# A transformer-and-Mamba block on one core: ScalarE's Silu for conv, z and MLP, dt made tile by tile, the rms norm folded into the layer norm, late ffn2 buffers, and output stores waited for in the next batch

## Chip, cores and metric

One core of a Trainium2 chip runs the whole program. The metric is the device time of one execution in microseconds (us); smaller is better. Engines: PE is TensorE (matrix products and transposes), DVE is VectorE, ACT is ScalarE, POOL is GpSimd, SP is SyncE, which issues the DMA transfers here. PEclk is the TensorE clock that the chip granted (1.00 is 2.4 GHz, 0.50 is 1.2 GHz).

## What is computed

For x of shape (16, 1024, 256), in fp32, four residual blocks, each fed with a layer norm of x:

```python
x = x + attn(_layernorm(x))      # 16 heads of 16, rope, causal softmax
x = x + ffn(_layernorm(x))       # fp6 block quantization of x and W (blocks of 32), x @ W.T + bias
x = x + block_b(_layernorm(x))   # below
x = x + ffn(_layernorm(x))       # "ffn2"

def block_b(x):                  # the input is already layer-normed: call it U
    x = x + mamba_mixer(rmsnorm(x))
    x = x + silu(rmsnorm(x) @ mlp_w1.T) @ mlp_w2.T
    return x

def rmsnorm(x): return x * rsqrt(mean(x * x) + EPS)

def mamba_mixer(x):
    xp, z = split(x @ in_proj_w.T)             # 512 channels each
    xc = silu(causal_conv4(xp) + conv_b)
    x_dbl = xc @ x_proj_w.T                    # dt_rank 16, B 16, C 16
    dt = softplus(x_dbl[..., :16] @ dt_proj_w.T + dt_proj_b)
    # scan over time, 512 channels x 16 states:
    # h = h * exp(dt * A) + (dt * xc) * B ;  y = sum_s h * C
    y = (y + xc * D) * silu(z)
    return y @ out_proj_w.T
```

## The kernel before

The program first loads and prepares the weights, runs the "front" of batch 0 (layer norm, Q, K and V, rope, and their split into bf16 pieces), and then loops over 16 batches of 1024 tokens. In the loop each engine has its own instruction list, written out in order by hand, and the engines meet through counting semaphores (`S("name")`); an instruction that waits holds everything behind it on its engine. At the end of each batch all engines meet in a barrier that also clears the semaphores. Tiles are 128 tokens or 128 channels (`NT = 8` token tiles, `ND = 4` channel tiles of the mixer); a half (`th`) is 512 tokens. PSUM has 8 banks of 512 fp32 columns. Nearly all of SBUF's working space is one `arena` that the stages share by hand-placed views.

A batch goes through these stages:

1. Attention: scores twice (once for the row maxima, which DVE reduces, once transposed for ACT's Exp), products with V, projection, `add_tiles(0, ...)` into X.
2. ffn1: layer norm, `quantize` on DVE, POOL's scaling, transposes (`turn`), product, `add_tiles(1, ...)`, which also takes the tile statistics of X and their variance.
3. Head of the mixer: `layer_norm(1, ...)` writes U; `squares` on ACT sums U's squares; POOL's `rms_power` makes the factor; `rms_rows` on DVE scales U; `turn(2, ...)` transposes; `in_proj` (16 units, 8 of xp and then 8 of z), the convolution (one tap on ACT, three on DVE), Silu, `x_proj`, then dt: product with `dtw`, softplus, as relu(v) + ln(1 + exp(-|v|)): Abs, Exp and Ln on ACT, relu on DVE, the sum on DVE or POOL (`times_u`, `dta`).
4. Scan: 64 units (`n`), each with two Exp on ACT (L751), POOL's product dt*u*B (L610), two scans on DVE (L1029), the product with C on DVE or POOL, and sums on PE.
5. MLP (`NMLP = 24` units), with the front of the next batch woven in (`FRONT_AT`); the two products of the MLP stand on L1331 and L1148.
6. ffn2: as ffn1, then the stores of X.

Silu before is x/2 * (1 + tanh(x/2)): the halves are put into the weights once at the start, ACT makes the Tanh (`tanh_c`, `tanh_z`, and L776 in the MLP), and DVE a product with one more term (`silu_c` L939, `silu_z` L945, L1054). Of the 8 halves of z, four are made ahead of dt and four behind it, since `TZ` and the banks have no room for more.

SP issues the DMAs. `front_transfers` writes the pieces of Q and K to a DRAM scratch (`store_pieces`, four times 12 transfers of 64 KB) and reads them back in the layout of the next batch's attention (`stack`, 2 bytes an element). The K rows of heads 8 to 15 (`HIGH`) lie where ffn2's buffers are, so they come last, once ffn2's transposes have read these buffers. Then come the four stores of X, 256 KB each, and the end of SP's list for the batch:

```python
sp.wait_ge(S("stack"), 16 * N_STACK)
sp.wait_ge(S("mrow"), 16 * PIECES * NG)
sp.wait_ge(S("out"), 16 * NT // 2)
```

## Time and profile before

| | us |
|---|---|
| three runs | 10166.09, 10169.27, 10170.76 |
| median | 10169.27 |
| the profiled execution's own time | 10163.77 |
| its span, first to last instruction | 10162.2 |
| mean granted TensorE clock | 0.898 |
| PE busy in the span | 7850.3 |
| DVE busy | 7748.1 |
| POOL busy | 4341.6 |
| ACT busy | 4313.8 |

The span is the time of all 16 batches, the weight preparation and the first front included. An engine's busy time is summed over stages that have different limits, so a share says little of what decides in a given stage. Matmul ends are modelled. The trace is of one execution; the runs beside it were timed without a profile.

### The profile page before, as it was taken

To read this page: it belongs to the slowest core of one execution; us is meant where nothing else is said; L and a number is where in the kernel's file an instruction comes from. 1 tells how busy PE (TensorE), PEld (TensorE's weight loads), DVE (VectorE), ACT (ScalarE), POOL (GpSimd) and SP (SyncE) were. 2 spreads that over 40 slices of the span, in tenths; PEclk is the share of its full clock that TensorE was granted. 3 is DMA by queue.
4 is the path that set the end of the run, shared out by engine and by line. 5 is a ranking of instruction groups with operands and counts; after the bars stand their busy time and mean duration, and the time that the engine had idled before them with its cause. 6 is when DMAs were issued, how large, how long until landed. Compare 5 with 4: busy or idle time off the path is not lost. (4 is left out here: it accounts for less than half of the span.)

```text
span 10162.2 us, 98876 instructions
## 1 busy us (share of the span) xinstructions
PE 7850.3 (77%) x31796; PEld 3765.7 (37%) x31796; DVE 7748.1 (76%) x12326; ACT 4313.8 (42%) x8247; POOL 4341.6 (43%) x2663
## 2 busy tenths in 40 slices
PE   5777787787877878777877878778787787777877
PEld 2343343433434334343343434334343243433434
DVE  5786877779687786876868778787787877868777
ACT  2534535254342543525435253352534535345352
POOL 1451714518154271532716336162361724517145
PEclk8898988989888898888989889898898988989889
DMA  3010020200202002020020200102011020200202
GB/s 76 1 40 12 5 47 1 50 1 9 43 0 50 1 9 43 0 51 1 14 38 0 51 1 21 30 0 51 1 29 23 0 51 1 41 11 5 47 0 50
DMA packets 248157, 229.92 MB, mean 23 GB/s; under 512 B 22918, under 2 KB 207494, under 8 KB 247446
## 3 DMA queue, kind: packets, MB, share of 16 engines
q1 hardware_dynamic: 247644, 223.49, 11.1%
q8 instruction: 272, 4.46, 0.2%
q14 instruction: 241, 1.97, 0.1%
HBM read 151.60 MB, written 70.25 MB: 22 GB/s over the span
## 5 line engine op out<-in xcount | busy, mean ns | idle before, releaser
L610 POOL TENSOR_TENSOR arena<-arena 128x1024 f32<-128x1024 f32 x1024 | 2436.6, 2390 | 1322.8 <-DVE arena L989 868.2
L751 ACT ACTIVATE PS<-arena,Aneg 128x512 f32<-128x512 f32 x2048 | 1410.5, 691 | 1627.9 <-DVE XNT L1029 883.3
L675 ACT ACTIVATE arena<-PS 128x512 f32<-128x512 f32 (+3 forms) x3072 | 1292.6, 507 | 888.6 <-PE PS L1192 882.1
L897 DVE TENSOR_REDUCE pm<-PS 128x1 f32<-128x512 f32 (+3 forms) x2048 | 1136.9, 583 | 448.5 <-PE PS L1172 296.2
L1169 PE MATMUL PS<-arena 96*128 96x512 bf16 (+3 forms) x3072 | 1110.8, 382 | 304.9 <-PEq L1389 195.1
L572 POOL TENSOR_SCALAR_AFFINE_SELECT arena<-arena 128x512 f32<-128x512 f32 x512 | 326.3, 637 | 2250.2 <-ACT arena L675 2250.2
L1306 PE MATMUL PS<-XNT,identf 128*128 128x512 f32 x2048 | 1009.1, 617 | 319.4 <-POOL XNT L593 319.4
L1306 PE MATMUL PS<-arena,identf 128*128 128x512 f32 x2048 | 1027.9, 626 | 161.9 <-DVE arena L1005 161.9
L1192 PE MATMUL PS<-arena 99*128 99x512 bf16 (+3 forms) x3072 | 889.1, 331 | 2.6
L1131 PE MATMUL PS<-identf,arena 128*128 128x128 f32 x1280 | 269.8, 371 | 787.0 <-POOL arena L562 672.1
L1291 PE MATMUL PS<-arena,sel 96*128 96x512 bf16 x1664 | 513.5, 391 | 391.1 <-DVE arena L1005 321.3
L657 ACT ACTIVATE XNT<-PS 128x512 f32<-128x512 f32 x320 | 184.4, 597 | 1363.8 <-PE PS L1131 1363.7
L1029 DVE TENSOR_TENSOR_SCAN arena<-PS,arena 128x512 f32<-128x512 f32 x512 | 596.5, 1206 | 134.7 <-POOL arena L610 131.1
L1204 PE MATMUL PS<-arena 128*32 128x512 f32 (+3 forms) x6144 | 651.2, 497 | 40.4 <-ACT arena L682 35.7
L1169 PEld LDWEIGHTS PS<-arena 96*128 96x128 bf16 x3072 | 312.7, 102 | 989.2 <-DVE pm L897 551.7
L1029 DVE TENSOR_TENSOR_SCAN arena<-PS,hlast,arena 128x512 f32<-128x512 f32 x512 | 626.8, 1265 | 32.0 <-POOL arena L610 21.8
L1306 PEld LDWEIGHTS PS<-XNT,identf 128*128 128x128 f32 x2048 | 373.3, 191 | 736.0 <-POOL XNT L593 438.0
L1306 PEld LDWEIGHTS PS<-arena,identf 128*128 128x128 f32 x2048 | 388.6, 197 | 667.5 <-issue 331.6
L1029 DVE TENSOR_TENSOR_SCAN XNT<-PS,hlast,arena 128x512 f32<-128x512 f32 x512 | 627.5, 1267 | 0.0
L593 POOL TENSOR_TENSOR XNT<-XNT,arena 128x1024 f32<-128x1024 f32 x256 | 601.9, 2351 | 48.1 <-ACT arena L765 30.1
L1029 DVE TENSOR_TENSOR_SCAN XNT<-PS,arena 128x512 f32<-128x512 f32 x512 | 596.7, 1206 | 33.1 <-POOL arena L610 28.8
L1005 DVE TENSOR_TENSOR arena<-arena,PS 128x1024 f32<-128x1024 f32 x512 | 613.1, 1197 | 0.0
(140 smaller groups left out, 13277.9 us busy)
## 6 DMA issues: line engine op xcount, KB each, us to landing
pieces_scratch<-arena SPq DMA_DIRECT2D x816, 64.0 KB
arena<-pieces_scratch SPq DMA_DIRECT2D x17, 1536.0 KB
arena<-in_x SPq DMA_DIRECT2D x17, 1024.0 KB, 6.1
U<-in_x SPq DMA_DIRECT2D x17, 1024.0 KB, 5.5
arena<-pieces_scratch SPq DMA_DIRECT2D x17, 1024.0 KB
arena<-pieces_scratch SPq DMA_DIRECT2D x34, 512.0 KB
out<-X SPq DMA_DIRECT2D x64, 256.0 KB, 12.1
arena<-pieces_scratch SPq DMA_DIRECT2D x34, 384.0 KB
```

Of the source, the lines that this page charges most:

```text
L593: nc.gpsimd.tensor_tensor(hs, hs, CB[:, POOL_SG.index(ksg)], ALU.mult).then_inc(S("hP"), 1)
L610: nc.gpsimd.tensor_tensor(DB[:, n % 2], DTU[:, j, half(th)].unsqueeze(1).to_broadcast([P, SP2, TH]), BB[:, SP2 * sg:SP2 * (sg + 1), :], AL ...
L675: A(PT[s % len(PT)][:, hh, 0:w], bank(t_bank(n))[:, 0:w], ACT.Exp, scale=DH ** -0.5)\
L751: A(bank(da_bank(m)), DT[:, j, half(th)], ACT.Exp, scale=Aneg[:, j, SP2 * sg + ss:SP2 * sg + ss + 1]).then_inc(S("dA"), 1)
L897: V_.tensor_reduce(out=dst, in_=bank(u % 3)[:, 0:w], op=ALU.max, axis=AX.X, negate=True).then_inc(S("red"), 1)
L1005: V_.tensor_tensor(hs, hs, PS[:, c_bank(0):c_bank(0) + SP2, :], ALU.mult)\
L1029: V_.tensor_tensor_scan(HS[n % len(HS)][:, ss, :], bank(da_bank(m)), DB[:, n % 2, ss, :], hlast[:, j, s:s + 1] if th else 0.0, ALU.mult, A ...
L1169: ins = MM(bank(u % 3)[:, 0:w], QS[0:SR, h, tile(i)], KS[0:SR, h, c * TH:c * TH + w], start=True, stop=not diag)
L1192: MM(bank(t_bank(n))[:, 0:w], KS[0:SR + PIECES, h, tile(j)], QS[0:SR + PIECES, h, q0:q0 + w], start=True, stop=True).then_inc(S("ST"), 1)
L1204: ins = MM(PS[VW * hh:VW * (hh + 1), 6, TH - w:TH], V[:, j, g * HG + hh, :], PT[s % len(PT)][:, hh, 0:w], start=j == 0, stop=s == last_of[oc])
L1291: ins = MM(bank(c_bank(ss)), sel[:, DS + SP2 * sg + ss, :], BCP[:, half(th)], start=True, stop=True)
L1306: ins = MM(bank(4 + jt % 2), identf[:, :], HS[k % len(HS)][:, ss, :], start=False, stop=sg == NSG - 1 and ss == SP2 - 1)
```

## The change

- Silu is ACT's own function for the conv output, z and the MLP; DVE's products with the Tanh and the halving of the weights are gone.
- `x_proj` takes both halves of tokens of one channel tile at a time, and is put between units of `in_proj`; all 8 halves of z are made ahead of dt.
- dt is made one 128x512 tile at a time: Abs of tile n, Exp of tile n-1 and Ln of tile n-2 follow each other on ACT (before: Exp and Ln over four tiles at once). A semaphore `dte` is new, `dtl` counts tiles.
- The first rms norm is folded into the layer norm: with variance v, U's mean square is v/(v+eps), so `rms` comes from v by one power, and `joint_rows` makes the rms-normed rows straight from X. U itself is written behind them.
- The quantizer reuses its source as its last buffer, and all four buffers of ffn2 lie at `LATE` places from 26624 up, clear of K. K is therefore read back for all heads at once, its first half early; nothing of the stack waits for ffn2 any more.
- The stores count on a semaphore of their own, `landed`, which the barrier doesn't clear; SP waits for them at the start of the next batch, and DVE waits for `x_free` before it writes X again. One block after the loop waits for the last stores.

```diff
@@ -147,13 +148,13 @@
...
+        LATE = ((26624, 27136, 27648, 28160), (28672, 29184, 30736, 31248),
+                (31760, 29696, 27648, 28160), (32272, 30208, 30736, 31248))
...
-            if f == 1 and p < NT // 4:
-                return view((12288 + 512 * p, 13312 + 512 * p, 14336, 14848, 15360)[n], 512)
-            return view(20480 * f + 2048 * n + 512 * p, 512)
+            return view(LATE[p][n] if f else 2048 * n + 512 * p, 512)
...
@@ -483,21 +476,22 @@
...
-            ones_rows(sp, LOW)
-            stack(sp, 1, LOW, half(0))
+            ones_rows(sp, ALL)
+            stack(sp, 1, ALL, half(0))
             store_pieces(sp, 2)
             store_pieces(sp, 3)
             sp.wait_ge(S("pcd"), N_PCD * NT // 2)
-            stack(sp, 1, LOW, half(1))
+            stack(sp, 1, ALL, half(1))
             if in_loop:
                 sp.wait_ge(S("pj"), NT * 3)
-            stack(sp, 0, slice(0, H), slice(0, T))
-            if in_loop:
-                sp.wait_ge(S("te_done"), 4 * NT // 2 + NT // 4)
-            ones_rows(sp, HIGH)
-            stack(sp, 1, HIGH, slice(0, T))
+            stack(sp, 0, ALL, slice(0, T))
+
+        N_OUT = 16 * NT // 2
 
         def sync_program(sp, b, next_b):
+            sp.wait_ge(landed, N_OUT)
+            sp.sem_clear(landed)
+            sp.sem_inc(S("x_free"), 1)
...
@@ -513,11 +507,10 @@
...
                 sp.dma_start(ov[bass.ds(b, 1)].squeeze(0)[:, 2 * p:2 * p + 2, :], X[:, 2 * p:2 * p + 2, :])\
-                  .then_inc(S("out"), 16)
+                  .then_inc(landed, 16)
             sp.wait_ge(S("x_loaded"), 16)
             sp.wait_ge(S("stack"), 16 * N_STACK)
             sp.wait_ge(S("mrow"), 16 * PIECES * NG)
-            sp.wait_ge(S("out"), 16 * NT // 2)
...
@@ -546,9 +539,15 @@
...
+            def joint_power(th):
+
+                pool.wait_ge(S("var"), NTH + th + 1)
+                nc.gpsimd.tensor_tensor(rms[:, tiles(th)], vr[:, tiles(th)], mhalf[:, tiles(th)], ALU.pow)\
+                  .then_inc(S("rm"), 1)
...
@@ -682,19 +681,11 @@
...
-            squares(0, "xn", NT)
             evacuate(2)
 
-            def tanh_z(k):
-                act.wait_ge(S("ip"), ND * NTH + k + 1)
-                if k >= 2:
-                    act.wait_ge(S("z"), k - 1)
-                A(TZ[:, k % 2, :], bank(z_bank(k)), ACT.Tanh).then_inc(S("tz"), 1)
-
-            def tanh_c(m):
+            def silu_c(m):
                 act.wait_ge(S("convd"), m + 1)
-                A(TC[:, m, :], XC[:, m, :], ACT.Tanh).then_inc(S("tc"), 1)
+                A(XC[:, m, :], XC[:, m, :], ACT.Silu).then_inc(S("xc"), 1)
...
@@ -706,24 +697,22 @@
...
-                    tanh_c(m - 1)
-            tanh_z(0)
-            tanh_z(1)
-            tanh_c(ND - 1)
-            tanh_z(2)
-            tanh_z(3)
+                    silu_c(m - 1)
+            def silu_z(k):
+                m, th = divmod(k, NTH)
+                act.wait_ge(S("ip"), ND * NTH + k + 1)
+                A(Z[:, m, half(th)], bank(k % 4), ACT.Silu).then_inc(S("z"), 1)
+
+            for k in range(3):
+                silu_z(k)
+            silu_c(ND - 1)
+            silu_z(3)
             for th in range(NTH):
-                act.wait_ge(S("xpr"), th + 1)
+                act.wait_ge(S("xpr"), ND)
                 A(DTR[0:DR, half(th)], bank(4 + th)[SR:SR + DR, :], ACT.Copy)
                 A(BCP[:, half(th)], bank(4 + th)[0:SR, :], ACT.Copy).then_inc(S("bca"), 1)
-            for n in range(ND * NTH):
-                th, j = divmod(n, ND)
-                act.wait_ge(S("dtp"), n + 1)
-                A(DT[:, j, half(th)], bank(DT_BANK[n]), ACT.Abs, bias=dtb[:, j:j + 1]).then_inc(S("dab"), 1)
-
-                if j == ND - 1:
-                    act.wait_ge(S("dab"), ND * (th + 1))
-                    own.did(A(DT[:, :, half(th)], DT[:, :, half(th)], ACT.Exp, scale=-1.0))
...
@@ -732,12 +721,22 @@
...
-            spread_b(0)
-            for th in range(NTH):
-                own.wait(own.n - NTH + 1 + th)
-                A(DT[:, :, half(th)], DT[:, :, half(th)], ACT.Ln, bias=1.0).then_inc(S("dtl"), 1)
-            for k in range(4, ND * NTH):
-                tanh_z(k)
+            def dt_tile(n):
+                th, j = divmod(n, ND)
+                return DT[:, j, half(th)]
+
+            for n in range(ND * NTH + 2):
+                if n < ND * NTH:
+                    act.wait_ge(S("dtp"), n + 1)
+                    A(dt_tile(n), bank(DT_BANK[n]), ACT.Abs, bias=dtb[:, n % ND:n % ND + 1]).then_inc(S("dab"), 1)
+                if 1 <= n <= ND * NTH:
+                    act.wait_ge(S("dab"), n)
+                    A(dt_tile(n - 1), dt_tile(n - 1), ACT.Exp, scale=-1.0).then_inc(S("dte"), 1)
+                if n >= 2:
+                    act.wait_ge(S("dte"), n - 1)
+                    A(dt_tile(n - 2), dt_tile(n - 2), ACT.Ln, bias=1.0).then_inc(S("dtl"), 1)
+                if n == 3:
+                    spread_b(0)
...
@@ -745,7 +744,7 @@
...
                     if m < SP2:
-                        act.wait_ge(S("z"), 5 + m)
+                        act.wait_ge(S("drl"), ND)
...
@@ -765,15 +764,14 @@
...
+                    th, f = divmod(n, NF)
                     act.wait_ge(S("h1"), n + 1)
-                    if n >= 2:
-                        act.wait_ge(S("hm"), n - 1)
-                    A(TM[:, n % 2, :], bank(n % MB), ACT.Tanh).then_inc(S("th"), 1)
+                    A(HM[:, f, half(th)], bank(n % MB), ACT.Silu).then_inc(S("hm"), 1)
...
@@ -786,12 +784,14 @@
...
+            if joint:
+                V_.tensor_scalar(vr[:, which], mv[:, which, 1], 1.0 + RMS_EPS, RMS_EPS * LN_EPS, ALU.mult, ALU.add)
             V_.tensor_scalar(ve[:, which], mv[:, which, 1], LN_EPS, None, ALU.add).then_inc(S(ready), 1)
...
@@ -881,10 +881,17 @@
...
+            def joint_rows(th):
+
+                dve.wait_ge(S("rm"), th + 1)
                 for i in range(NT)[tiles(th)]:
-                    V_.tensor_scalar(RM[k][i], U[:, i, :], rms[:, i:i + 1], None, ALU.mult).then_inc(S("R"), 1)
+                    V_.tensor_scalar(RM[0][i], X[:, i, :], mv[:, i, 0:1], rms[:, i:i + 1],
+                                     ALU.subtract, ALU.mult).then_inc(S("R"), 1)
...
@@ -1049,12 +1038,8 @@
...
-                    th, f = divmod(n, NF)
-                    dve.wait_ge(S("th"), n + 1)
-                    V_.scalar_tensor_tensor(out=HM[:, f, half(th)], in0=TM[:, n % 2, :], scalar=1.0,
-                                            in1=bank(n % MB), op0=ALU.add, op1=ALU.mult).then_inc(S("hm"), 1)
                     if n == NORM_AT:
-                        rms_rows(1, 1)
+                        rms_rows(1)
...
@@ -1073,7 +1058,8 @@
...
-            dve.wait_ge(S("pcd"), N_PCD * NT // 2)
+            dve.wait_ge(S("p3"), NT)
+            dve.wait_ge(S("q"), NT // 2 + NT // 4)
...
@@ -1224,29 +1210,25 @@
...
-            for n in range(ND * NTH + 4):
-                if n >= 4:
-                    pe.wait_ge(S("xp"), n - 3)
-                in_proj(n)
-            for th in range(NTH):
-                for j in range(ND):
-                    pe.wait_ge(S("xc"), j + 1)
+            def x_proj(j):
+                pe.wait_ge(S("xc"), j + 1)
+                for th in range(NTH):
                     ins = MM(bank(4 + th)[0:SR + DR, :], xpw[:, j, :], XC[:, j, half(th)], start=j == 0, stop=j == ND - 1)
                 ins.then_inc(S("xpr"), 1)
-            for n in range(ND * NTH):
-                th, j = divmod(n, ND)
-                pe.wait_ge(S("bca"), th + 1)
-                if n == 2:
-                    pe.wait_ge(S("z"), 4)
-                if n >= 6:
-                    pe.wait_ge(S("dab"), n - 5)
-                    pe.wait_ge(S("drl"), n - 5)
-                MM(bank(DT_BANK[n]), dtw[:, tile(j)], DTR[0:DR, half(th)], start=True, stop=True)\
-                    .then_inc(S("dtp"), 1)
+
+            for n in range(2 * ND * NTH):
+                if n >= 4:
+                    pe.wait_ge(S("xp"), min(n - 3, ND * NTH))
+                if n >= ND * NTH + 4:
+                    pe.wait_ge(S("z"), n - ND * NTH - 3)
+                in_proj(n)
+                for j in range(ND):
+                    if n == X_AT[j]:
+                        x_proj(j)
...
@@ -1255,14 +1237,22 @@
...
+            for n in range(ND * NTH):
+                th, j = divmod(n, ND)
+                pe.wait_ge(S("bca"), th + 1)
+                if n < 4:
+                    pe.wait_ge(S("z"), 5 + n)
+                if n == 4:
+                    pe.wait_ge(S("bc"), NTH)
+                if n >= 6:
+                    pe.wait_ge(S("drl"), n - 5)
+                MM(bank(DT_BANK[n]), dtw[:, tile(j)], DTR[0:DR, half(th)], start=True, stop=True)\
+                    .then_inc(S("dtp"), 1)
+                if n == 1:
+                    pe.wait_ge(S("bc"), NTH)
+                    spread_b(0)
+            spread_b(1)
...
@@ -1387,6 +1378,12 @@
                 block.tensor(tensor_program)
 
             nc.all_engine_barrier(sems_to_clear=range(nums[0], nums[-1] + 1))
+
+        with nc.Block() as block:
+            @block.sync
+            def _(sp):
+                sp.wait_ge(landed, N_OUT)
+        nc.all_engine_barrier()
 
 
 # ---- launch: one core; inputs and outputs as the reference has them ----
```

In three places of the program the order on an engine changes. The first is ACT's list around dt, before; L722 is Abs, L726 Exp, L733 a copy of B (`spread_b`), L738 Ln, L693 the Tanh of z, and L751 the first Exp of the scan:

```order
L718 ACTIVATE arena<-PS 96x512
L722 ACTIVATE arena<-PS,dtb 128x512 [waits dtp] x4
L726 ACTIVATE arena<-arena 128x4x512 [waits dab]
L722 ACTIVATE arena<-PS,dtb 128x512 [waits dtp] x4
L726 ACTIVATE arena<-arena 128x4x512 [waits dab]
L733 ACTIVATE arena<-PS 128x1024 [waits Bg]
L738 ACT_TABLE_LOAD
L738 ACTIVATE arena<-arena 128x4x512 [waits dve_own] x2
```

Now, from the first Abs on (L731 Abs, L734 Exp, L737 Ln, L722 the copy of B):

```order
L731 ACTIVATE arena<-PS,dtb 128x512 [waits dtp] x2
L734 ACT_TABLE_LOAD
L734 ACTIVATE arena<-arena 128x512 [waits dab]
L731 ACTIVATE arena<-PS,dtb 128x512 [waits dtp]
L734 ACTIVATE arena<-arena 128x512 [waits dab]
L737 ACT_TABLE_LOAD
L737 ACTIVATE arena<-arena 128x512 [waits dte]
L731 ACTIVATE arena<-PS,dtb 128x512 [waits dtp]
L734 ACT_TABLE_LOAD
L734 ACTIVATE arena<-arena 128x512 [waits dab]
L737 ACT_TABLE_LOAD
L737 ACTIVATE arena<-arena 128x512 [waits dte]
```

The pattern load, Exp, load, Ln goes on to the last tile: ACT's list has 7 loads on L734 and 7 on L737, then one on L750 ahead of the scan's first Exp, one on L688 ahead of the first Silu of the conv, one on L774 ahead of the first Silu of the MLP, and one on L665 at the head of the loop: 18 in a batch. Before there are two, on L738 and L693.

The second place is PE's list between the last units of `in_proj` for xp and dt. Before, after 12 units of `in_proj` (L1227; four more follow dt), comes all of `x_proj` (L1238) and then the dt products (L1248):

```order
L1227 MATMUL PS<-XNT,ipw 128x512 [waits te_done,xp]
L1227 MATMUL PS<-XNT,ipw 128x512
L1238 MATMUL PS<-arena,xpw 112x512 [waits xc] x8
L1248 MATMUL PS<-arena,dtw 128x512 [waits bca] x2
L1248 MATMUL PS<-arena,dtw 128x512 [waits z,bca]
L1248 MATMUL PS<-arena,dtw 128x512 [waits bca] x3
L1248 MATMUL PS<-arena,dtw 128x512 [waits drl,dab,bca] x2
```

Now `in_proj` is L1213, `x_proj` L1220 and dt L1249; these rows stand behind the 11th unit of `in_proj`, and three more units of z, with the same waits as the last of them, stand between these and the dt rows:

```order
L1220 MATMUL PS<-arena,xpw 112x512 [waits xc]
L1220 MATMUL PS<-arena,xpw 112x512
L1213 MATMUL PS<-XNT,ipw 128x512 [waits te_done,xp]
L1213 MATMUL PS<-XNT,ipw 128x512
L1220 MATMUL PS<-arena,xpw 112x512 [waits xc]
L1220 MATMUL PS<-arena,xpw 112x512
L1213 MATMUL PS<-XNT,ipw 128x512 [waits te_done,z,xp]
L1213 MATMUL PS<-XNT,ipw 128x512
```

So four more units of `in_proj` stand ahead of dt, and `x_proj` is no longer in one piece behind the last Silu of the conv.

The third place is the end of SP's list for a batch. Before (L466 reads pieces back, as rows x heads x tokens; L474 the rows of ones; L515 the stores):

```order
L466 DMA arena<-pieces_scratch 48x8x512 [waits pcd]
L466 DMA arena<-pieces_scratch 32x8x512
L466 DMA arena<-pieces_scratch 16x8x512
L466 DMA arena<-pieces_scratch 48x16x1024 [waits pj]
L466 DMA arena<-pieces_scratch 32x16x1024
L466 DMA arena<-pieces_scratch 16x16x1024
L474 DMA arena<-in_ones 3x4096 [waits te_done]
L466 DMA arena<-pieces_scratch 48x8x1024
L466 DMA arena<-pieces_scratch 32x8x1024
L466 DMA arena<-pieces_scratch 16x8x1024
L515 ISA [waits x1]
L515 DMA out<-X 128x2x256
```

Now the same stretch:

```order
L459 DMA arena<-pieces_scratch 48x16x512 [waits pcd]
L459 DMA arena<-pieces_scratch 32x16x512
L459 DMA arena<-pieces_scratch 16x16x512
L459 DMA arena<-pieces_scratch 48x16x1024 [waits pj]
L459 DMA arena<-pieces_scratch 32x16x1024
L459 DMA arena<-pieces_scratch 16x16x1024
L509 ISA [waits x1]
L509 DMA out<-X 128x2x256
```

The last group of K is gone from here: half of it now goes with the first half of K, which is read back earlier in the MLP, and half with the rows at the top. The last row of SP's list for the batch waited for `mrow,out,stack,x_loaded` and now waits for `mrow,stack,x_loaded`; SP's first row in the batch now waits for `out_landed`.

## Rows read from the trace of the kernel before

**Rows 1.** The page, busy time and share of the span by engine.
```profile
PE 7850.3 (77%) x31796; PEld 3765.7 (37%) x31796; DVE 7748.1 (76%) x12326; ACT 4313.8 (42%) x8247; POOL 4341.6 (43%) x2663
```

**Rows 2.** Waits of the whole execution (engine, line, releaser: total us, times, longest).
```profile
PE PS L1169 <- PEq L1389: 195.1, 15, 13.5
...
SPq L520 <- DMA out<-X: 156.0, 16, 10.2
```

**Rows 3.** Timeline, end of the second batch (start, us, engine, line, what, count, [idle before]).
```profile
1364.21 2.98 SPq L466 DMA_DIRECT2D arena<-pieces_scratch  x6
...
1374.46 4.25 SPq L466 DMA_DIRECT2D arena<-pieces_scratch  x3
...
1388.34 7.25 SPq L515 DMA_DIRECT2D out<-X  x4
...
1394.63 0.42 DVE L854 TENSOR_TENSOR X<-X,PS 128x256 f32<-128x256 f32 x1 [0.44 <-PE PS L1148]
1407.24 1.28 ACT L666 ACTIVATE arena<-identf,Dcol 128x128 f32<-128x128 f32 x4 [16.04 <-PEq L1389]
```

**Rows 4.** Windows of that stretch (us, engines' busy time, then PEclk, DMA share, GB/s).
```profile
1364.00:1370.00 6.00, 1.12 (x4) 0.72 (x4) 5.66 (x13) 0.60 (x1) 1.05 (x1) 0.52 0.87 151
1370.00:1390.00 20.00, 8.37 (x27) 6.64 (x28) 17.46 (x42) 1.00 (x2) 6.86 (x5) 0.59 1.09 149
1390.00:1402.00 12.00, 4.59 (x19) 3.62 (x17) 1.69 (x4) 0.79 (x2) 0.00 (x0) 0.78 1.07 184
1402.00:1406.00 4.00, 0.00 (x0) 0.00 (x0) 0.00 (x0) 0.00 (x0) 0.00 (x0) 0.50 0.36 127
```

**Rows 5.** Timeline, head of the mixer in the third batch.
```profile
1597.59 2.83 DVE L799 TENSOR_SCALAR U<-X,mv,rstd 128x256 f32<-128x256 f32 x8
...
1601.32 1.14 DVE L887 TENSOR_SCALAR arena<-U,rms 128x256 f32<-128x256 f32 x4 [0.90 <-POOL rms L553]
...
1605.62 21.25 PE L1227 MATMUL PS<-XNT,ipw 128*128 128x512 f32 x48
...
1611.65 7.76 DVE L952 SCALAR_TENSOR_TENSOR arena<-arena,convw 128x1024 f32<-128x1024 f32 x6 [7.63 <-ACT arena L706]
...
1619.33 1.22 DVE L939 SCALAR_TENSOR_TENSOR arena<-arena 128x1024 f32<-128x1024 f32 x1
...
1629.39 1.06 ACT L697 ACTIVATE arena<-arena 128x1024 f32<-128x1024 f32 x1 [2.94 <-DVE arena L952]
...
1632.87 4.54 PE L1238 MATMUL PS<-arena,xpw 128*112 128x512 f32 x10 [1.22 <-DVE arena L939]
...
1638.55 1.50 ACT L722 ACTIVATE arena<-PS,dtb 128x512 f32<-128x512 f32 x2
```

**Rows 6.** ACT's timeline between dt and the scan, third batch.
```profile
1650.79 1.02 ACT L733 ACTIVATE arena<-PS 128x1024 f32<-128x1024 f32 x1
1651.83 1.28 ACT L738 ACT_TABLE_LOAD   x1
1653.12 3.71 ACT L738 ACTIVATE arena<-arena 128x2048 f32<-128x2048 f32 x2
...
1660.65 1.29 ACT L751 ACTIVATE PS<-arena,Aneg 128x512 f32<-128x512 f32 x2
```

**Rows 7.** The same two moments of the second batch.
```profile
975.15 1.14 DVE L887 TENSOR_SCALAR arena<-U,rms 128x256 f32<-128x256 f32 x4 [0.90 <-POOL rms L553]
...
1036.23 1.29 ACT L751 ACTIVATE PS<-arena,Aneg 128x512 f32<-128x512 f32 x2
```

**Rows 8.** ACT's groups by line and shape (count, busy us, mean ns, idle before).
```profile
L722 ACT ACTIVATE arena<-PS,dtb 128x512 f32<-128x512 f32 x128 | 86.8, 683 | 41.4 <-PE PS L1248 39.2
...
L726 ACT ACTIVATE arena<-arena 128x2048 f32<-128x2048 f32 x32 | 61.1, 1910 | 1.0
```

**Rows 9.** MLP of the second batch, timeline and window (columns as above).
```profile
1281.00 6.49 DVE L799 TENSOR_SCALAR arena<-arena,mv,rstd 128x256 f32<-128x256 f32 x8
...
1286.00:1362.00 76.00, 75.65 (x288) 50.66 (x286) 43.81 (x85) 17.09 (x32) 17.57 (x18) 0.98 0.25 64
```

130 lines of the change are left out of this document (54 added, 76 removed), and 4 rows, old and new, of the table names.

## The prediction

> **What bounds the kernel now.** I read the shares first [rows 1]: PE is busy 77% and DVE 76% of the span, ACT and POOL 43% and 42%. No engine decides everywhere, so each edit must be priced in its own stage. The list of waits shows where all engines stand still together: PE waits 195.1 us in 15 places for the next batch to be let go, 13.0 us each, and SP's longest late wait is for the stores of X, 156.0 us in 16 [rows 2]. The timeline of one such place [rows 3] shows the order: the last sum into X ends at 1395.05, the last store is issued by 1395.6, and the next batch starts at 1407.24. The windows show why the stores land so late [rows 4]: from 1370 to 1402 the DMA engines are busy all the time (share 1.07 to 1.09), with the pieces of Q and K, and the stores stand behind these.
>
> Then I looked at where ACT is the path, since most of the edits are ACT's. In the head of the mixer the chain runs from the rms rows (1601.32) through transposes, in_proj, the conv on DVE, the last Silu, x_proj (PE starts on its last ten pieces at 1632.87), to the first Abs at 1638.55 [rows 5]; from there ACT works nearly without a pause, Abs, Exp, Ln and the last four Tanh, to the scan's first Exp at 1660.65 [rows 6]. In the MLP PE is busy 75.65 of 76 us [rows 9]. The scan between them is not touched.
>
> **The head, up to dt.** The folded norm lets the rms rows start when DVE has finished the statistics, where U is written now: 1597.6 instead of 1601.32 [rows 5], 3.7 us earlier. The powers of POOL hardly hold it up: the first half's variance is known earlier, and I take the second half's power as hidden behind the four rows of the first, 1.4 us (the eight rows of U take 2.83). One more small DVE instruction takes an estimated 0.1, so 3.6. PE starts in_proj at 1602.0. It then has 16 units of in_proj and all of x_proj without a gap: 48 pieces take 21.25 us and 10 pieces 4.54 [rows 5], that is 0.43 to 0.45 each; 80 pieces make 35 us. Does it wait for the conv? DVE's conv starts at 1608.05 (1611.65 less 3.6) and takes 7.76 for two tiles, so 15.6 for four now that the products L939 between them (1.22 each) are gone, with 0.3 for a tap of ACT: 1624. With its Silu (1.06) and what ACT has in front of it the last tile is there at 1626.7, and PE needs it at 1628. No wait. So PE reaches the dt products at 1637.0 and ACT its first Abs at 1638.0, against 1638.55: all that the fold and the shorter conv win is spent on the four halves of z that have moved ahead of dt. They are no loss, as they no longer follow it.
>
> **dt on ACT.** Here is the price. Per batch: 8 Abs of 0.683 [rows 8] are 5.5. Sixteen Exp and Ln of 512 columns: 1.91 us for 2048 columns [rows 8] and 1.06 for 1024 [rows 5] give 0.83 ns a column and 0.21 fixed, so 0.635 each, 10.2 in all. The copy of B is 1.02. The loads: ACT's new list has 14 within dt and one ahead of the scan's first Exp. One costs 1.31: the copy of B ends at 1651.81, the load takes 1.28, and Ln begins at 1653.12 [rows 6]. Fifteen are 19.6. Where two instructions follow without a load they overlap by 0.09 (two of 1.90 in 3.71), 0.8 in all. With 0.3 for the second dt product the sum is 35.8, so the scan's first Exp starts at 1673.8 instead of 1660.65: 13.1 us later. In the second batch the same stretch was 61.1 us long and not 59.3 [rows 7], against the third [rows 5, 6], as PE ran slower there; there the loss is 11.3. I take 12.5 for a batch. Nothing hides it: the scan can't start without ACT, and PE, DVE and POOL have no other work ready. The other three loads cost nothing: that at the head of the loop falls into ACT's idle time there (16.04 us before [rows 3]), that of the conv is ahead of a Silu that waits for DVE anyway (2.94 us for the last one [rows 5]), that of the MLP ahead of one that waits for PE. If all of the last two were seen, they would cost 2.6 us a batch.
>
> The Trainium skill (ScalarE: Activation LUTs, What ACT_TABLE_LOAD costs) puts a switch at 1.28 us for the load and 1.38 for a drain, 2.66 in all. The trace agrees with the first part and shows no drain between L733, the load and L738. By the page's sum the 13 extra loads of dt and the scan would cost 17.6 us a batch more than by the rows.
>
> **The end of the batch.** After 1364.2 SP now issues the second half of K for all heads (1.57 MB, before 0.79), then Q (3.15 MB), and no third group. The windows moved 151 x 6 + 149 x 20 = 3.89 MB by 1390 [rows 4], which is what half of K's second half and Q have (3.93). The 0.79 MB more take 4.3 to 5.2 us at 184 or 151 GB/s: landed at 1394.5 to 1396, with the landing's own delay I take 1396. By then the last store is issued (1395.6) and no longer waited for. From the landing of the last store, about 1405.3 (9.75 us of SP's wait on average behind 1395.6 [rows 2]), to the restart at 1407.24 are 1.9 us. The new restart is at 1397.9, 9.3 us earlier. The bounds: 9.7 if the stack lands before the last store is issued, 6.3 if it lands at 1399. I take 9.0. The new wait for the stores stands at the head of SP's next list; behind it are the rows of the maxima, which follow a whole group of scores, while the stores, 1.05 MB more at 184 GB/s, land by 1402. DVE needs x_free only after all of the attention.
>
> K's first half is now twice as long in the MLP, where DMA is at 0.25 [rows 9]: nothing. The quantizer in three buffers has the same instructions.
>
> **The MLP.** PE is busy 75.65 of 76 us [rows 9], so DVE's 16 products and ACT's wait for them are worth nothing. Only before it does PE wait for the front's norm: DVE's eight rows take 6.49 us where those of U take 2.83 [rows 5], as POOL's sum of X and U runs beside them. Without the product ahead of them they start a little sooner, and one row may come through before POOL starts: 0.3, an eighth of 2.83.
>
> **The sum.** 16 x 12.5 = 200; 16 x 0.3 = -5; 15 boundaries x 9.0 = -135. The last stores stand behind 0.8 MB less, -5, and so does the end of the first front, -5. Together +50. The profiled execution took 10163.8, so 10214; the median of the runs lies 5.5 above it: 10219 us, 0.5% slower. Faster or slower by 0.2%, about 20 us, is what a measurement of this kernel can tell from no change.
>
> **Rivals.**
> - *One table for Exp and Ln (faster, chance 0.05).* If the loads within dt were not executed, or cost next to nothing, 14 x 1.31 = 18.3 us a batch fall away: the head ends 5.8 us earlier than before, and the time is 10219 - 293 = 9926. It decides the sign from a price of 1.09 us a load downwards (50 us over 16 x 14 are 0.22 less than 1.31). For it: dt asks for nothing but Abs, Exp, Ln and a copy, so one set with all of them would do. Against it: the trace has a load between Exp and Ln now [rows 6], and the new list names 14. The Trainium skill (ScalarE: Activation LUTs, Table sets) says that one set holds both Exp and Ln; the trace shows that this program doesn't use it alone.
> - *PE keeps 2.4 GHz (no change, chance 0.11).* PE's pause before the transposes becomes 3.6 us shorter; if its clock then doesn't fall, the first pieces of in_proj aren't slow (21.25 against 48 x 0.43 = 20.6, and as much again in the transposes) and after the short pause between batches the next one starts faster too: 2 us a batch, 10187.
> - *The stack lands late, or the scan starts slowly (chance 0.11).* If the long K transfers share badly with Q, or PE, which has little to do for 35 us of dt, begins the scan at 1.2 GHz and so holds up the first units, 3 us a batch come on top: 10267.
> - *A switch costs what the page says (0.03).* 10219 + 16 x 17.6 = 10500.
>
> The forecast itself has 0.70, with 10195 to 10245 as its own range: 11.3 to 13.1 in the head, 8 to 9.5 at the boundary. The range for 8 in 10 reaches to both neighbours, 10185 to 10265. Faster by over 0.2%: 0.05 and a hundredth of the clock's case, 0.06. Within 0.2%: the rest of that case and the edge of the forecast, 0.12. Slower: 0.82.
>
> **What the new profile would show.** The rms rows 3.6 us earlier after the statistics; no gap on PE between in_proj, x_proj and the dt products; Abs some 40 us behind the rms rows; 18 loads a batch of 1.28 on ACT, and 35 to 36 us from the first Abs to the scan's first Exp instead of 22; 3 to 4 us instead of 12.2 between the last sum into X and the next batch; the same scan and MLP. The forecast is wrong if loads are hidden or missing, if the gap between batches doesn't fall below 6 us, or if PE waits in the conv.

## The result, and the profile after

The changed kernel takes 10262.0 us (median of 4 runs, 10261.2 to 10263.8); the kernel before took 10167.7 beside it (4 runs, 10166.1 to 10170.8). The ratio is 1.0093, with a 95% interval of 1.0075 to 1.0110: 0.9% slower. The forecast was 10219, the range 10185 to 10265. So the sign is right and the range just holds, but the change costs 94 us where 50 were forecast. The profiled span is 10259.2 us, against 10162.2. Of all the executions behind the numbers below, one, of the run with four tiles at once, took 22539 us at a granted clock of 0.381, against 0.90 in its three others; it counts in no ratio, and its cause is not known.

The shares of the page, against [rows 1], show DVE 308 us less busy, as its products with the Tanh are gone, and ACT 306 more. ACT's increase is not DVE's work: 16 more table loads a batch are 328 us of it, and the rest of ACT's work has become a little less:

```profile
PE 7794.6 (76%) x31796; PEld 3740.2 (36%) x31796; DVE 7440.0 (73%) x11906; ACT 4619.8 (45%) x8439; POOL 4328.3 (42%) x2631
```

ACT's groups by line show what came. The first two rows are the loads within dt, seven a batch on each line, 287 us in all; the other four are one a batch each:

```profile
L734 ACT ACT_TABLE_LOAD x112 | 143.7, 1283 | 2.0
L737 ACT ACT_TABLE_LOAD x112 | 143.7, 1283 | 2.0
L665 ACT ACT_TABLE_LOAD x16 | 20.5, 1283 | 214.9 <-PEq L1380 152.6 <-PEq L1370 62.3
L688 ACT ACT_TABLE_LOAD x16 | 20.5, 1283 | 0.3
L750 ACT ACT_TABLE_LOAD x16 | 20.5, 1283 | 0.3
L774 ACT ACT_TABLE_LOAD x16 | 20.5, 1283 | 0.3
```

The head of the mixer in the third batch, timeline (compare [rows 5]):

```profile
1607.51 2.83 DVE L888 TENSOR_SCALAR arena<-X,mv,rms 128x256 f32<-128x256 f32 x8
...
1610.25 2.66 DVE L799 TENSOR_SCALAR U<-X,mv,rstd 128x256 f32<-128x256 f32 x8
...
1611.50 18.09 PE L1213 MATMUL PS<-XNT,ipw 128*128 128x512 f32 x40
...
1629.43 3.60 PE L1220 MATMUL PS<-arena,xpw 128*112 128x512 f32 x8
...
1639.73 7.03 PE L1213 MATMUL PS<-XNT,ipw 128*128 128x512 f32 x16
...
1646.69 1.98 PE L1249 MATMUL PS<-arena,dtw 16*128 16x512 f32 x4
```

The rms rows now come ahead of the rows of U, and from 1611.50 to 1646.69, 35.2 us, PE goes from one product to the next without idle time. ACT's timeline then shows dt. The rows from 1664.11 on are a tile in full: from one Abs to the next are 4.46 us (4.46 and 4.47 in the tiles beside it), and 2.57 of them are two loads:

```profile
1647.85 0.69 ACT L731 ACTIVATE arena<-PS,dtb 128x512 f32<-128x512 f32 x1 [0.46 <-PE PS L1249]
...
1664.11 0.67 ACT L731 ACTIVATE arena<-PS,dtb 128x512 f32<-128x512 f32 x1
1664.80 1.28 ACT L734 ACT_TABLE_LOAD   x1
1666.09 0.63 ACT L734 ACTIVATE arena<-arena 128x512 f32<-128x512 f32 x1
1666.74 1.28 ACT L737 ACT_TABLE_LOAD   x1
1668.03 0.63 ACT L737 ACTIVATE arena<-arena 128x512 f32<-128x512 f32 x1
1668.57 0.67 ACT L731 ACTIVATE arena<-PS,dtb 128x512 f32<-128x512 f32 x1
...
1682.00 1.28 ACT L750 ACT_TABLE_LOAD   x1
1683.29 1.30 ACT L750 ACTIVATE PS<-arena,Aneg 128x512 f32<-128x512 f32 x2
```

The end of the second batch, timeline (compare [rows 3]): K's second half and Q are issued at 1379.84, the last sum into X ends at 1411.20, and the next batch's first product is at 1416.90:

```profile
1379.84 8.30 SPq L459 DMA_DIRECT2D arena<-pieces_scratch  x6
...
1403.97 7.77 SPq L509 DMA_DIRECT2D out<-X  x4
...
1410.78 0.42 DVE L854 TENSOR_TENSOR X<-X,PS 128x256 f32<-128x256 f32 x1 [0.44 <-PE PS L1134]
1416.75 1.28 ACT L665 ACT_TABLE_LOAD   x1 [9.92 <-PEq L1380]
...
1416.90 0.28 PE L1155 MATMUL PS<-arena 96*128 96x128 bf16 x1 [6.16 <-PEq L1380]
```

The windows of that stretch (columns as in [rows 4]) show at what rate K's half and then Q came in, 150 and 145 GB/s. These two hold 4.55 of the 4.72 MB. The last of Q comes slowly, with the first packets of the stores between its own: 106 GB/s in the third window, with the DMA engines as busy as before:

```profile
1380.00:1390.00 10.00, 3.09 (x11) 2.52 (x12) 8.61 (x22) 1.19 (x2) 2.67 (x3) 0.55 1.02 150
1390.00:1411.00 21.00, 10.29 (x38) 7.93 (x37) 15.59 (x34) 1.19 (x2) 4.95 (x4) 0.73 1.08 145
1411.00:1413.00 2.00, 0.00 (x0) 0.00 (x0) 0.20 (x1) 0.00 (x0) 0.00 (x0) 1.00 1.08 106
```

SP's waits in the whole execution show who ends the gap now. The stores' wait of [rows 2] is gone, and the pieces of Q (L513) are waited for 3.3 us a batch after the last store is issued; at their new place (L493) the stores hold SP for 0.7 us a batch, and PE has begun by then:

```profile
SPq L513 <- DMA arena<-pieces_scratch: 53.4, 16, 3.7
...
SPq L493 <- DMA out<-X: 10.8, 15, 0.8
```

Where the 94 us are: means over the 16 batches, in us, each the distance in the trace between the instructions named. In the last row the 16th batch counts up to the span's end; over the 15 boundaries between batches alone it is 12.5 before and 6.0 after.

| stretch | before | after | difference | forecast |
|---|---|---|---|---|
| first scores to the end of ffn1's last sum | 189.4 | 189.2 | -0.2 | 0 |
| to the first rms row | 4.9 | 1.3 | -3.7 | -3.6 |
| to the first Abs | 38.1 | 40.3 | +2.2 | +3.0 |
| to the scan's first Exp | 21.7 | 35.4 | +13.7 | +13.1 |
| to the end of the last scan | 225.8 | 224.8 | -1.0 | 0 |
| to the MLP's first product | 12.2 | 12.2 | 0 | 0 |
| to ffn2's last sum into X | 120.9 | 122.3 | +1.4 | -0.3 |
| to the next batch's first scores | 12.5 | 6.1 | -6.4 | -9.0 |
| sum | 625.6 | 631.6 | +6.0 | |

The first batch's scores start at 154.3 us instead of 153.2 (forecast: 5 earlier). 16 x 6.0 and 1.1 are the 97 us between the spans.

### The profile page after: what moved, and what is told of

Read it like the earlier page. It is cut to its first block and busy times, and to the rows that moved or that the text cites. A ratio compares the mean times of both kernels' runs of the same rounds, so it can differ in the third digit from the quotient of the medians.

```text
span 10259.2 us, 98252 instructions
## 1 busy us (share of the span) xinstructions
PE 7794.6 (76%) x31796; PEld 3740.2 (36%) x31796; DVE 7440.0 (73%) x11906; ACT 4619.8 (45%) x8439; POOL 4328.3 (42%) x2631
## 3 DMA queue, kind: packets, MB, share of 16 engines
q1 hardware_dynamic: 259782, 223.48, 11.7%
q8 instruction: 272, 4.46, 0.2%
## 5 line engine op out<-in xcount | busy, mean ns | idle before, releaser
L750 ACT ACTIVATE PS<-arena,Aneg 128x512 f32<-128x512 f32 x2048 | 1411.8, 691 | 1616.9 <-DVE XNT L1018 870.8
L1296 PE MATMUL PS<-arena,identf 128*128 128x512 f32 x2048 | 989.6, 605 | 161.8 <-DVE arena L994 161.8
L1190 PE MATMUL PS<-arena 128*32 128x512 f32 (+3 forms) x6144 | 651.2, 497 | 40.4 <-ACT arena L681 35.7
```

What stands on the lines that cost most here:

```text
L750: A(bank(da_bank(m)), DT[:, j, half(th)], ACT.Exp, scale=Aneg[:, j, SP2 * sg + ss:SP2 * sg + ss + 1]).then_inc(S("dA"), 1)
L1190: ins = MM(PS[VW * hh:VW * (hh + 1), 6, TH - w:TH], V[:, j, g * HG + hh, :], PT[s % len(PT)][:, hh, 0:w], start=j == 0, stop=s == last_of[oc])
L1296: ins = MM(bank(4 + jt % 2), identf[:, :], HS[k % len(HS)][:, ss, :], start=False, stop=sg == NSG - 1 and ss == SP2 - 1)
```

## Experiments

Each ratio is to the kernel before, run on the same chip; the stretches are those of the table, means over 16 batches. The profiles of before and after suggested three questions: are the loads really the price of dt, what is the gap between batches made of, and why did the MLP get longer.

**All Exp, then all Ln.** Same instructions, 2 loads within dt instead of 14.

```diff
-            for n in range(ND * NTH + 2):
+            for n in range(ND * NTH + 1):
...
-                if n >= 2:
-                    act.wait_ge(S("dte"), n - 1)
-                    A(dt_tile(n - 2), dt_tile(n - 2), ACT.Ln, bias=1.0).then_inc(S("dtl"), 1)
...
+            for n in range(ND * NTH):
+                act.wait_ge(S("dte"), n + 1)
+                A(dt_tile(n), dt_tile(n), ACT.Ln, bias=1.0).then_inc(S("dtl"), 1)
```

> The changed kernel with one thing different: on ScalarE all eight Exp of dt come first (still one 128x512 tile each, one behind the Abs of its tile), then all eight Ln. 14 table loads in dt become 2; the count and shape of Abs, Exp and Ln stay. Theory A (the loads are the price): 12 x 1.31 = 15.7 us less between the first Abs and the scan's first Exp, 35.4 becomes 19.7, and the time is 10262 - 251 = 10011. Theory B (the loads partly fill time in which ScalarE would wait anyway for TensorE's dt products or VectorE's relu): the stretch stays at 24 or more, 10080 or more. Theory C (the narrow instructions are the price): under 3 us less, over 10214.

Measured: 9993.3 us, ratio 0.9824 (0.9808 to 0.9841). From the first Abs to the scan's first Exp 19.3 us instead of 35.4. Theory A holds. The time is 18 us under its 10011, mostly because MLP and ffn2 take 1.4 us less a batch too, 22 us in all, which no theory had (more on this under the later front). With this one repair the change is 1.8% faster than the kernel before. ACT's timeline in the third batch shows the two loads that are left within dt (L734 and L739), the eight Ln in one piece behind the second, and the scan's own load (L750):

```profile
1612.17 1.28 ACT L734 ACT_TABLE_LOAD   x1
...
1622.99 1.28 ACT L739 ACT_TABLE_LOAD   x1
1624.28 4.27 ACT L739 ACTIVATE arena<-arena 128x512 f32<-128x512 f32 x8
1628.57 1.28 ACT L750 ACT_TABLE_LOAD   x1
1629.87 1.30 ACT L750 ACTIVATE PS<-arena,Aneg 128x512 f32<-128x512 f32 x2
```

**Eight loads.** Two tiles at a time.

```diff
+            def dt_pair(k):
+                for n in (2 * k, 2 * k + 1):
+                    act.wait_ge(S("dab"), n + 1)
+                    A(dt_tile(n), dt_tile(n), ACT.Exp, scale=-1.0).then_inc(S("dte"), 1)
+                for n in (2 * k, 2 * k + 1):
+                    act.wait_ge(S("dte"), n + 1)
+                    A(dt_tile(n), dt_tile(n), ACT.Ln, bias=1.0).then_inc(S("dtl"), 1)
```

> The changed kernel with dt made two tiles at a time: two Abs, two Exp, two Ln, four times over, 8 table loads where there were 14. Theory A (each load is worth its 1.31 us): 6 x 1.31 = 7.9 us less a batch, 27.5 us from the first Abs to the scan's first Exp, 10136. Theory B (loads partly hide): the first six taken away are worth more, or less, than the next six; the time is not midway between 10262 and that of the kernel with two loads, 10100 or under, or 10170 or over.

Measured: 10117.1, ratio 0.9943 (0.9927 to 0.9960); 26.9 us in that stretch. The first six loads taken away are worth 8.5 us and the next six 7.6, that is 1.42 and 1.27 each, 1.34 over all twelve. The time, 10117.1, fits neither theory's number: it is 19 under A's 10136, since MLP and ffn2 again take 1.4 us less (22 us in all), and 10 under the middle between 14 and 2 loads. The loads themselves are priced by the stretch, where A's 27.5 comes near. A load costs its 1.28 us and the small overlap of two instructions in a row, 0.09. That the second six are worth less is ACT's waiting: with two loads it is idle for 0.5 us more in this stretch than with eight, mostly waiting for the dt products.

**Four tiles at once**, as in the kernel before.

```diff
+                if j == ND - 1:
+                    act.wait_ge(S("dab"), ND * (th + 1))
+                    A(DT[:, :, half(th)], DT[:, :, half(th)], ACT.Exp, scale=-1.0).then_inc(S("dte"), 1)
```

> The changed kernel with Exp and Ln of dt over four tiles at once, as in the kernel before, and all else of the change kept. By the sum: 8 Abs 5.5, 4 of 2048 columns 7.6, the copy 1.0, 3 loads 3.9, 0.3 for the second product: 18.3 us from the first Abs to the scan's first Exp, 17.1 less than 35.4, so 10262 - 274 = 9988. If ScalarE has to wait for the Abs of a whole half and for its own Exp as it did before (22.1 with four Tanh of 0.6 in it, 19.7 without): 20 to 21, 10020 to 10030, no better than tile by tile with two loads. Either way faster than the kernel before by 1.4 to 1.8%.

Measured: 9996.8, ratio 0.9822 (0.9802 to 0.9842); 19.8 us in the stretch. So the plain sum of 18.3 was too low, by 1.5 us. ACT's timeline shows the reason: it waits for the dt products, which it needs before it can start on an Exp, where the narrow Exp of the kernel with two loads fill most of these waits (ACT idle for 1.0 us a batch in the stretch, against 2.4 here):

```profile
1614.57 0.69 ACT L731 ACTIVATE arena<-PS,dtb 128x512 f32<-128x512 f32 x1 [0.90 <-PE PS L1249]
1615.94 0.69 ACT L731 ACTIVATE arena<-PS,dtb 128x512 f32<-128x512 f32 x1 [0.69 <-PE PS L1249]
1616.65 1.28 ACT L734 ACT_TABLE_LOAD   x1
1617.94 1.91 ACT L734 ACTIVATE arena<-arena 128x2048 f32<-128x2048 f32 x1
```

Working tile by tile is therefore no loss in itself; what cost the time is the order of the functions.

**The rms rows behind the rows of U.** DVE's two loops and POOL's powers in the old order.

```diff
-            for th in range(NTH):
-                joint_rows(th)
             for th in range(NTH):
                 layer_norm(1, th, lambda i: U[:, i, :])
+            for th in range(NTH):
+                joint_rows(th)
```

> The changed kernel with the rms-normed rows written behind the eight rows of U instead of ahead of them (VectorE, and GpSimd's powers in that order too). Theory A (from these rows to dt TensorE has no slack): the rows start 2.7 us later and so does all that follows, 16 x 2.7 = 43, so 10305. Theory B (the conv or the four units of z ahead of dt take it up): 10262 to 10270. If TensorE's clock is held up by the shorter or longer pause, up to 2 us a batch more or less, which would show in in_proj's first pieces.

Measured: 10316.5, ratio 1.0141 (1.0124 to 1.0157), 0.0048 or 49 us above the changed kernel (A had 43). The rows start 2.75 us later, and 0.6 more is lost before dt, as the transposes and in_proj's first pieces are slower. Theory A, with 16 x 2.75 = 44 of the 49: in this stretch each microsecond of the start reaches the end.

**The stores waited for at the end again**, the new order of transfers kept.

```diff
             sp.wait_ge(S("mrow"), 16 * PIECES * NG)
+            sp.wait_ge(landed, N_OUT)
```

> The changed kernel with SyncE's wait for the four stores of X also at the end of the same batch, as before the change. The order of the transfers stays the new one. Theory A (the wait for the stores was the longer part of the gap): the last store lands 8.7 us after its issue, the pieces of Q some 3.3 us after it, so the next batch starts 5.4 us later, 15 x 5.4 = 81, so 10343. Theory B (Q and the stores land together, as they share the DMA engines): under 1 us a batch, 10262 to 10277.

Measured: 10296.3, ratio 1.0128 (1.0111 to 1.0145). The gap is 8.5 us, 2.4 more than 6.1. Neither number of mine fits. The median of 8.7 us from issue to landing is one over all four stores of a batch, and I had taken it for the last. In the changed kernel's trace the first store of a batch takes 10.9 us from issue to landing and the last 6.2 on average, so the last lands some 2.5 us after SP's wait for Q is over.

**The stores alone, on the kernel before.**

```diff
+            sp.wait_ge(landed, N_OUT)
+            sp.sem_clear(landed)
+            sp.sem_inc(S("x_free"), 1)
...
-                  .then_inc(S("out"), 16)
+                  .then_inc(landed, 16)
...
-            sp.wait_ge(S("out"), 16 * NT // 2)
```

> The kernel before with one part of the change alone: the stores are waited for in the next batch, and VectorE waits for them ahead of the attention's sums. The transfers keep the old order, with the K rows of heads 8 to 15 last. Theory A (these K rows, 2 KB packets, land about 1401 to 1402 in the second batch, the stores at 1405.3): the gap of 12.5 us falls by 3.5 to 4, 10168 - 56 = 10112. Theory B (the new order was not needed for the gap, all but the stores is landed when the last is issued): the gap falls by 9, 10168 - 135 = 10033.

Measured: 10147.7, ratio 0.9983 (0.9974 to 0.9993). The gap is 10.5 us instead of 12.5, so it fell by 2.0 where theory A had 3.5 to 4. SP now waits for the last K rows instead, and they land only 2.0 us a batch before the stores did (7.7 us of waiting against 9.75):

```profile
SPq L525 <- DMA arena<-pieces_scratch: 123.5, 16, 8.9
```

**Q for heads 8 to 15 waited for later.**

```diff
-            stack(sp, 0, ALL, slice(0, T))
+            stack(sp, 0, slice(0, H // 2), slice(0, T))
+            stack(sp, 0, slice(H // 2, H), slice(0, T), q_late)
...
+                    if u == FIRST_HIGH:
+                        pe.wait_ge(q_late, 16 * len(RUNS[0]))
+                        pe.sem_clear(q_late)
```

> The changed kernel with the read of Q for heads 8 to 15 counted apart: SyncE doesn't wait for it at the end of the batch, TensorE does, ahead of the first scores of head 8 in the next batch. Theory A (the pieces of Q, which land 3.3 us after the last store is issued, are what now holds the gap at 6.1 us): the gap falls to 2.7, 15 x 3.4 = 51, so 10211. Theory B (it is something else, the barrier or the other transfers): no change, 10262.

Measured: 10195.2, ratio 1.0029 (1.0018 to 1.0041), 0.0064 or 65 us below the changed kernel. Theory A: the gap falls to 2.9 us. And the first batch starts at 140.8 us instead of 154.3, which I had not counted: without these 13.5 us theory A's 10211 would be near.

With the four cases the gap can be taken apart. PE's wait for the next batch to be let go is one row in each of the lists of waits; here the rows of the changed kernel, of the stores at the end, of the stores alone on the kernel before, and of the late Q, each from its own list:

```profile
PE PS L1155 <- PEq L1380: 96.3, 15, 6.9
```

```profile
PE PS L1156 <- PEq L1381: 133.8, 15, 10.2
```

```profile
PE PS L1175 <- PEq L1396: 163.6, 15, 12.1
```

```profile
PE PS L1161 <- PEq L1386: 47.9, 15, 3.3
```

Per batch, with [rows 2]: 13.0 in the kernel before; 10.9 with the stores' wait moved alone; 8.9 with the new order and the stores waited for at the end; 6.4 with both edits; 3.2 with half of Q let go as well. The order is worth 4.1 to 4.5, the stores 2.1 to 2.5.

**Tanh in the MLP again.**

```diff
-                    A(HM[:, f, half(th)], bank(n % MB), ACT.Silu).then_inc(S("hm"), 1)
+                    A(TM[:, n % 2, :], bank(n % MB), ACT.Tanh).then_inc(S("th"), 1)
...
+                    V_.scalar_tensor_tensor(out=HM[:, f, half(th)], in0=TM[:, n % 2, :], scalar=1.0,
+                                            in1=bank(n % MB), op0=ALU.add, op1=ALU.mult).then_inc(S("hm"), 1)
```

> The changed kernel with the MLP's Silu as it was before: Tanh on ScalarE and a product on VectorE, w1 halved at the start. TensorE is busy without a gap there in both, so the work taken from VectorE is worth nothing. MLP and ffn2 take 122.3 us from the first product to the last sum in the changed kernel and 120.9 in the one before; 0.9 of the 1.4 is a stretch at 1.2 GHz at the start of the MLP that lasts longer. Theory A (the clock's stretch comes from when VectorE lets the next front's norm go, which Silu moved): it is back at 121.4 or less, 10262 - 14 = 10248. Theory B (the stretch has another cause, or Silu has none of it): 10262 within 5.

Measured: 10259.1, ratio 1.0092 (1.0075 to 1.0108); MLP and ffn2 122.3. Theory B: Silu in the MLP is worth nothing, and has no part in the 1.4 us. The run shows one thing more. With Tanh the loads at the head of the loop and before the MLP are gone (16 loads a batch instead of 18, no row of them on the MLP's line or at the loop's head), and the time is the same, so these two cost nothing where they stand.

**The front two units later in the MLP.**

```diff
-        FRONT_AT = (3, 4, 5, 6, 7, 9, 10, 12, 13, 15, 16, 18, 20)
+        FRONT_AT = (5, 6, 7, 8, 9, 10, 11, 12, 13, 15, 16, 18, 20)
```

> The changed kernel with the next batch's front put two units later into the MLP (steps at units 5, 6, 7, 8, 9, 10, 11, 12 and on, instead of 3, 4, 5, 6, 7, 9, 10, 12 and on). TensorE then has units 4 and 5 of w1's product, 1.7 us each at 2.4 GHz, to do in the 3.3 us in which it waits for the front's norm, and the granted clock fell to 0.50 right behind that pause. Theory A (the pause, and the 1.2 GHz behind it, are what the MLP has left to give, and the 1.4 us that MLP and ffn2 grew by are clock): MLP and ffn2 fall from 122.3 to between 116.5 and 119, 16 x 3.3 to 5.8, so 10170 to 10209, and there is no stretch at 0.50 in the MLP's first 20 us. Theory B (the clock falls anyway, for what TensorE did before): the pause alone is filled, 119 to 119.5, about 10212. Theory C (the front, started later, is late at the MLP's end): no gain or a loss.

Measured: 10154.2, ratio 0.9992 (0.9982 to 1.0002), 0.0101 or 103 us below the changed kernel. MLP and ffn2 take 115.8 us, 6.5 less, even more than theory A had. Windows of 2 us of the changed kernel, second batch, 10 us after the MLP's first product (the last three columns are PEclk, DMA share, GB/s). In the 2 us before them PE did nothing, and PEclk was still 1.00:

```profile
1298.90:1300.90 2.00, 0.82 (x4) 0.82 (x5) 2.00 (x4) 0.00 (x0) 0.97 (x1) 0.52 0.00 0
1300.90:1302.90 2.00, 2.00 (x5) 0.97 (x4) 1.06 (x4) 0.60 (x1) 0.00 (x0) 0.50 0.88 237
1302.90:1304.90 2.00, 2.00 (x6) 0.86 (x5) 0.00 (x0) 0.25 (x1) 0.00 (x0) 0.50 0.83 286
1304.90:1306.90 2.00, 2.00 (x7) 1.15 (x6) 0.00 (x0) 0.94 (x2) 0.00 (x0) 0.77 0.00 1
```

The same in the kernel before, from the same distance behind its first product (1274.17):

```profile
1284.20:1286.20 2.00, 0.59 (x3) 0.59 (x4) 2.00 (x5) 0.00 (x0) 0.88 (x1) 0.88 0.01 3
1286.20:1288.20 2.00, 2.00 (x6) 0.97 (x5) 1.89 (x6) 0.60 (x1) 0.00 (x0) 0.50 0.73 229
1288.20:1290.20 2.00, 2.00 (x8) 1.13 (x7) 0.00 (x0) 0.49 (x1) 0.00 (x0) 0.76 0.84 292
1290.20:1292.20 2.00, 2.00 (x9) 1.05 (x8) 0.69 (x1) 0.93 (x3) 0.00 (x0) 1.00 0.00 1
```

And with the front later, where PE has no pause (first product at 1283.8):

```profile
1293.80:1295.80 2.00, 2.00 (x9) 1.00 (x8) 2.00 (x4) 0.88 (x3) 1.06 (x1) 1.00 0.00 0
1295.80:1297.80 2.00, 2.00 (x9) 1.04 (x8) 1.15 (x4) 0.88 (x3) 0.00 (x0) 1.00 0.76 198
```

In both kernels a stretch at 1.2 GHz begins around the end of PE's pause (3.3 us in the changed kernel, 3.5 before). In the changed one PEclk is at 0.50 for longer, 6.8 us against 3.4, and PE's work in the MLP comes 0.9 us later for it. With the pause filled, the stretch is gone. The 6.5 us can be made up, as an estimate, from 3.3 of pause and half of the 5.7 us that PE then worked at half the clock.

The traces show that the two lengths of the stretch are no property of the MLP's code. MLP and ffn2 take about 120.8 us or about 122.3, batch by batch, and hardly anything between: 120.8 to 121.0 in all batches of the kernel before, 122.3 in all of the changed one, but in the kernel with eight loads 13 batches take 120.7 and 3 take 122.4, with the same instructions. In the short ones PEclk falls 11 to 12 us behind the MLP's first product and is back after 3.4, in the long ones it falls at 10.1 to 10.7, still within the pause, and is back after 6.8. What decides between the two was not tested.

**Two loads and the late Q together; then the later front as well.**

> The changed kernel with all Exp of dt ahead of all Ln, and the read of Q for heads 8 to 15 waited for by TensorE in the next batch. If the two gains add up (0.9824 and 0.0064 of the kernel before): 0.976, about 9925. If the shorter gap brings a clock that eats some of it: up to 9945.

> The same with the front two units later in the MLP as well. If the front's move brings 3.3 to 5.8 us a batch as TensorE's pause and its clock would have it, and is independent of the rest: 9925 less 53 to 93, 9832 to 9872.

Measured: 9922.2, ratio 0.9762 (0.9746 to 0.9779), and 9845.7, ratio 0.9687 (0.9670 to 0.9703), the fastest of all: 3.1% under the kernel before. The gains add up. Both are near what was expected of them. The last one's stretches: 19.1 us from Abs to Exp, 116.3 for MLP and ffn2, 2.8 for the gap.

## Why the prediction was right in its sign, and where it was short

- **The head up to dt: right.** The rms rows come 3.7 us earlier (forecast 3.6), PE has no pause from in_proj to dt (35.2 us, forecast 35.0), and the first Abs is 40.3 us behind the first rms row (forecast 40.4). The experiment with the rows second confirms that there is no slack: 2.75 us a batch cost 49 us in all.
- **dt on ACT: right.** 35.4 us against a sum of 35.8, and with 1.34 a load measured by taking twelve away. The head as a whole costs 12.2 us a batch against 12.5.
- **The other loads hidden: right.** The one on L665 falls into the gap; at 1416.75 it begins together with PE's first scores, which don't wait for it. That on L688 precedes a Silu that nothing was late for: PE has its 35.2 us without a pause. And without those on L665 and L774, in the run with Tanh in the MLP, the time is the same.
- **The end of the batch: the term mis-sized.** "I take 9.0": measured 6.4 (6.6 over the 15 boundaries alone). The step that failed is "landed at 1394.5 to 1396". It rested on 184 or 151 GB/s for the added K rows and on 151 and 149 for the rest, 31.8 us from the first issue to the landing. Measured from the issue at 1379.84 to the end of SP's wait at 1414.8 they are 35.0. K's half and Q came in at 150 and 145 GB/s up to 1411, which alone would give 32.2; the other 2.8 are the last 0.17 MB, at 106 GB/s, and the landing. (SP's wait begins as the last store is issued, at 1411.74, and lasts 3.1 us in this batch.) Set against the last sum, as the forecast's clock is, 1414.8 is 1398.6. The next batch starts 2.1 later (forecast 1.9). For a landing at 1399 the text gave 6.3, its own lower bound; I chose the value near the other end. Of its own signs of being wrong, a gap that doesn't fall below 6 us, the 6.0 measured is at the edge, and far from the 3 to 4 that it named. The text did not ask how much each edit is worth alone; by the four cases the larger part is the order of the transfers, not the stores' wait.
- **The MLP: the sign missed.** "0.3 less" became 1.4 more, by the clock: 0.9 in the MLP behind PE's pause, 0.5 at ffn2's end, where PE's last products, too, run some pieces longer at 1.2 GHz. That the low clock goes with the pause is shown by filling it. Why the stretch is longer in this kernel is not: with Silu undone it stays, while with two or eight loads in dt, far ahead of it, most batches go back to 120.7 and a few stay at 122.3. I leave that open.
- **The first front and the scan.** "The end of the first front, -5" became +1.1: SP waits for all of K's second half and Q there, 26.9 us against 23.4. The scan gained 1.0 us a batch that no step had, about half of it in its first 50 us. There PEclk differs: from the scan's first Exp it is 0.50 for the first 11.6 us in the changed kernel, while before it falls only 4.0 us behind the Exp but comes back only at about 14.2. With two loads in dt the clock comes back between 11.7 and 14.2, batch by batch, and the scan takes between 224.9 and 225.8 us with it, the instructions being the same. So this too looks like clock and not like the edits to z, but no run tests it. The windows at 0.50 in the third batch, of the changed kernel and of the one before:

```profile
1683.30:1694.90 11.60, 6.30 (x12) 2.06 (x13) 8.82 (x8) 8.31 (x14) 8.28 (x4) 0.50 0.00 0
```

```profile
1664.70:1674.90 10.20, 7.08 (x11) 2.54 (x12) 9.06 (x8) 4.83 (x8) 6.54 (x4) 0.50 0.00 0
```

- **The sum.** Against the forecast: the gap and the end +37, the MLP +27, the first front +6, the scan -16, the head and the attention -8; together +46, and 50 + 46 is 96 of the 97 measured. That the time lies within the range is in part luck: it does so by 3 us, and the scan's 16 us came from nothing that the text had.
- **The rivals.** A common table for Exp and Ln is out: all 224 loads of dt are in the trace. The rival with the dearer switch is out as well: the runs show at most 0.14 beside the 1.28 of the load. The 1.38 us of drain that the Trainium skill (ScalarE: Activation LUTs, What ACT_TABLE_LOAD costs) adds to it is in none of them. PE did not keep 2.4 GHz: in_proj's first 40 pieces take 18.09 us, where 0.43 each would be 17.2. The late stack did come, with 2.6 of its 3 us a batch, but not the slower scan that I had tied to it, though PE did begin the scan at 1.2 GHz. The measured time lies at that rival's number, but for the late stack and the MLP's clock together, less the scan's gain. I gave it 0.11, and it should have had more, since the text's own bounds already allowed it.

## What to carry to other kernels

Count the changes of function on ACT, not its instructions: here a pipeline that took each tile through Abs, Exp and Ln paid nearly two table loads a tile (14 for 8), one from Ln to Exp and one from Exp to Ln (Abs and the copy brought none). The same tiles taken function by function cost no more than wide instructions (19.3 us against 19.8, the times alike within the noise), as narrow Exp fill the waits for their producer. Where several transfers are waited for at one point, move the last, see the next one come up, and go on: only both edits of this change, and a third, took the gap from 13.0 to 3.2 us. In the MLP, where PE is the limit, a short pause cost twice its length, and independent work that already stood behind it filled it at no cost. And a stretch can change its length through the clock when only something far ahead of it was edited: look at it batch by batch before the edit is blamed.
